# Cross attention of a fused block: projections laid over more steps, half of the query projections after the prologue, a new order of the prologue

## The edit

The projections of the next batch stand in 15 steps between (0, 5) and (3, 4), in a new order: three values, the keys of the first half, four values, the keys of the second half. The context of the next batch is loaded in two halves, its high parts are made in other steps, and its low parts before and after the queries of the last unit. The sums are inverted at step 5 in place of step 1. In the prologue only queries 0 to 3 are projected; 4 to 7 come in unit 0, from a second widened weight buffer. VectorE makes all four low parts of the first context and keeps the first two key columns before it splits the value weights. Bias blocks 1 and 2 are issued once the first four key projections are filled.

```diff
@@ -44,16 +44,19 @@
 NEAR = {0: [3, 4], 1: [5], 2: [6], 3: [7]}
 FAR = {5: [0, 1], 6: [2]}
 EXP_AT = {1: (0, 0), 2: (0, 1), 4: (1, 0), 5: (1, 1)}
-C_AT = {(0, 6): 0, (1, 0): 1, (1, 1): 2, (1, 2): 3}
+C_AT = {(0, 0): 0, (0, 3): 1, (0, 6): 2, (1, 0): 3}
 
 PROJECTIONS = [("k", 0, j) for j in range(NCOL)] + [("v", f) for f in range(TB)] + [("k", 1, j) for j in range(NCOL)]
-PROJECT_FROM = TB + 3
-PROJECT_AT = dict(zip([divmod(PROJECT_FROM + n, TB) for n in range(len(PROJECTIONS))], PROJECTIONS))
+NEXT_PROJECTIONS = ([("v", f) for f in range(3)] + [("k", 0, j) for j in range(NCOL)] + [("v", f) for f in range(3, TB)]
+                    + [("k", 1, j) for j in range(NCOL)])
+PROJECT_STEPS = [5, 6, 8, 9, 11, 12, 14, 15, 16, 18, 19, 21, 22, 24, 25]
+PROJECT_AT = dict(zip([divmod(n, TB) for n in PROJECT_STEPS], NEXT_PROJECTIONS))
 
 FIRST_AT = {f: [2 * (f - 4), 2 * (f - 4) + 1] for f in range(4, 4 + NCOL)}
 FIRST_EXP_AT = {6: [(0, 0), (0, 1)], 9: [(1, 0)], 10: [(1, 1)]}
 SECOND_AT = HALVES[1][0] // P // 2
-SUMS_AT, FOLD_AT, CT_AT = 1, 3, 5
+QUERIES_AT = {(0, 0): [4, 5], (0, 3): [6, 7]}
+SUMS_AT, FOLD_AT, CT_AT = 5, 3, 5
 
 
 NH, KV, DH = 32, 4, 64
@@ -175,7 +178,8 @@
     total = [sb(late, f"total{r}", [P, 2, 2]) for r in range(2)]
     inverse = [sb(late, f"inverse{r}", [P, 2]) for r in range(2)]
     stats, mv, std = sb(late, "q_stats", [P, NT, 6]), sb(late, "q_mv", [P, NT, 2]), sb(late, "q_std", [P, NT])
-    wq, wq_wide = sb(keep.starting, "wq", [P, KC, D]), sb(Region(probs_at, keep.late.end), "wq_wide", [P, KC, QH * D])
+    wq = sb(keep.starting, "wq", [P, KC, D])
+    wq_wide = [sb(where, f"wq_wide{r}", [P, KC, QH * D // 2]) for r, where in enumerate((Region(probs_at, keep.late.end), keep.starting))]
     xn, xnT = sb(keep.starting, "q_xn", [P, NT, D]), sb(keep.starting, "q_xnT", [P, KC, TOK])
 
     score_bank, turn_bank, proj_bank, out_bank = bank[0:2], bank[2:4], bank[4:6], bank[6:8]
@@ -204,7 +208,7 @@
 
     ONE, TWO = 1, 2
     STACK_PARTS = 3
-    QUERIES_FIRST, QUERIES_AFTER = 4, {1: [4, 5], 3: [6, 7]}
+    QUERIES_FIRST = NPAIR // 2
     FULL = 16 * STACK_PARTS
 
     def turn_of(b, a, f):
@@ -220,7 +224,7 @@
         return (b * KC + c) * NCOL + j
 
     def before_projection(b, event):
-        return b * len(PROJECTIONS) + PROJECTIONS.index(event)
+        return b * len(PROJECTIONS) + (NEXT_PROJECTIONS if b else PROJECTIONS).index(event)
 
     def projected(b, event):
 
@@ -230,7 +234,7 @@
         return proj_bank[before_projection(b, event) % 2]
 
     def queries_to(p):
-        return (turn_bank + score_bank)[p // 2][:, (p % 2) * TOK:(p % 2 + 1) * TOK]
+        return (turn_bank + proj_bank)[p // 2][:, (p % 2) * TOK:(p % 2 + 1) * TOK]
 
     def before_group(a, f):
         return (a, f - 1) if f else (a - 1, TB - 1)
@@ -247,11 +251,11 @@
     def sync(sp, meanwhile):
         chunked = lambda ap: ap.rearrange("(k p) n -> p k n", p=P)
 
-        def load_context(b):
+        def load_context(b, half):
             if b:
 
-                sp.wait_ge(p_filled, len(PROJECTIONS) * b)
-            for i, (k, cols) in enumerate(PARTS):
+                sp.wait_ge(p_filled, projected(b - 1, ("k", KC - 1, NCOL // 2 * (half + 1) - 1)))
+            for i, (k, cols) in list(enumerate(PARTS))[half * KC:(half + 1) * KC]:
                 sp.dma_start(raw_c[:, k, cols], dram["ctxT"][b, k, :, cols]).then_inc(c_loaded[i], 16)
 
         def stack_keys(u, i):
@@ -273,14 +277,17 @@
         sp.dma_start(x_all[:, :, :], dram["x"].rearrange("(t p) d -> p t d", p=P)).then_inc(x_loaded, 16)
         sp.dma_start(ident[:, :], dram["ident"]).then_inc(ident_loaded, 16)
         sp.dma_start(raw_wk[:, :, :], chunked(dram["wk"])).then_inc(wk_loaded, 16)
-        load_context(0)
+        load_context(0, 0)
+        load_context(0, 1)
         sp.dma_start(raw_wv[:, :, :], chunked(dram["wv"])).then_inc(wv_loaded, 16)
         load_bias(0)
-        load_bias(1)
-        load_bias(2)
         sp.dma_start(bo_x[:, :], dram["bo_x"]).then_inc(bo_loaded, 16)
         sp.dma_start(bv[:, :], dram["bv"]).then_inc(late_loaded, 16)
         sp.dma_start(fold[:, :, :], dram["fold"]).then_inc(late_loaded, 16)
+
+        sp.wait_ge(p_filled, projected(0, ("k", 0, NCOL - 1)))
+        load_bias(1)
+        load_bias(2)
         for u in range(2):
             for i in range(2):
                 stack_keys(u, i)
@@ -288,10 +295,12 @@
         load_bias(4)
         load_bias(5)
         for u in range(2, NU):
+            if u % NQ == 2 and u // NQ + 1 < B:
+                load_context(u // NQ + 1, 0)
             for i in range(2):
                 stack_keys(u, i)
             if u % NQ == 2 and u // NQ + 1 < B:
-                load_context(u // NQ + 1)
+                load_context(u // NQ + 1, 1)
             if u == 3:
                 load_bias(6)
                 load_bias(7)
@@ -299,9 +308,9 @@
 
     def gpsimd(pool):
         def context_low(b, i):
-            if b and i == 0:
-
-                pool.wait_ge(qs_ready, 2 * unit(b, 0))
+            if b and i % KC == 0:
+
+                pool.wait_ge(qs_ready, 2 * unit(b, 0) - (2 if i == 0 else 0))
             k, cols = PARTS[i]
             pool.wait_ge(c_high, 2 * KC * b + i + 1)
             nc.gpsimd.tensor_tensor(cT[1][:, k, cols], raw_c[:, k, cols], cT[0][:, k, cols].bitcast(F32),
@@ -317,7 +326,7 @@
             if b == 0:
                 pool.wait_ge(q_kept, 2 * a + 2)
 
-            pool.wait_ge(c_ready, 2 * KC * (b + 1))
+            pool.wait_ge(c_ready, 2 * KC * (b + 1) + (KC if a == NQ - 1 and b + 1 < B else 0))
             if u:
                 pool.wait_ge(qs_ready, 2 * u)
             for i in range(2):
@@ -336,8 +345,6 @@
         pool.wait_ge(stack_zeroed, 1)
         layer_norm_root(pool, nc, std, keep.minus_half, chain, std_ready)
 
-        pool.wait_ge(c_ready, 2 * KC - 1)
-        context_low(0, 2 * KC - 1)
         pool.wait_ge(mask_loaded, 16)
         stack_queries(0, 0)
         stack_queries(0, 1)
@@ -349,11 +356,13 @@
                                 bo_x[:, :].rearrange("p (a n) -> p a n", a=1).to_broadcast([P, NT, D]), ALU.add).then_inc(keep.bo_added, 1)
         for b in range(B):
             stack_queries(b, 2)
+            if b + 1 < B:
+                for i in range(KC):
+                    context_low(b + 1, i)
             stack_queries(b, 3)
             if b + 1 < B:
-                for i in range(2 * KC):
+                for i in range(KC, 2 * KC):
                     context_low(b + 1, i)
-            if b + 1 < B:
                 stack_queries(b + 1, 0)
                 stack_queries(b + 1, 1)
 
@@ -366,12 +375,15 @@
 
         def project(b, event):
             n = before_projection(b, event)
-            if event in (PROJECTIONS[0], PROJECTIONS[NCOL // 2]):
-
-                pe.wait_ge(c_ready, 2 * KC * b + KC * (1 + PROJECTIONS.index(event) // 2))
+            if event == (NEXT_PROJECTIONS if b else PROJECTIONS)[0]:
+                pe.wait_ge(c_ready, 2 * KC * b + KC)
+            if event == ("k", 0, NCOL // 2):
+                pe.wait_ge(c_ready, 2 * KC * (b + 1))
             if n >= 2:
 
                 pe.wait_ge(p_kept, n - 1)
+            if n in (len(PROJECTIONS), len(PROJECTIONS) + 1):
+                pe.wait_ge(q_kept, NPAIR)
             to = bank_of(b, event)
             if event[0] == "k":
                 c, (at, n) = event[1], COLS[event[2]]
@@ -385,8 +397,12 @@
 
         def project_queries(p):
 
+            r, at = divmod(p, QUERIES_FIRST)
+            if p == QUERIES_FIRST:
+                pe.wait_ge(wq_spread, 2 * KC)
+                pe.wait_ge(p_kept, len(PROJECTIONS))
             for k in range(KC):
-                last = nc.tensor.matmul(queries_to(p), wq_wide[:, k, p * P:(p + 1) * P], xnT[:, k, :],
+                last = nc.tensor.matmul(queries_to(p), wq_wide[r][:, k, at * P:(at + 1) * P], xnT[:, k, :],
                                         start=(k == 0), stop=(k == KC - 1))
             last.then_inc(q_filled, 1)
 
@@ -467,6 +483,8 @@
             u = unit(b, a)
             if f == CT_AT and u and a == 0:
                 turn_heads(b - 1)
+            for p in QUERIES_AT.get((a, f), []) if b == 0 else []:
+                project_queries(p)
             if b + 1 < B and (a, f) in PROJECT_AT:
                 project(b + 1, PROJECT_AT[a, f])
             if b + 1 == B:
@@ -504,13 +522,11 @@
         pe.wait_ge(w_step, 2)
         for event in PROJECTIONS[:NCOL]:
             project(0, event)
-            for p in QUERIES_AFTER.get(event[2], []):
-                project_queries(p)
         pe.wait_ge(w_step, 4)
         for f, event in enumerate(PROJECTIONS[NCOL:]):
             project(0, event)
             if f == min(FIRST_AT):
-                pe.wait_ge(q_kept, NPAIR)
+                pe.wait_ge(q_kept, QUERIES_FIRST)
             for m in FIRST_AT.get(f, []):
                 piece(0, 0, m)
 
@@ -591,6 +607,8 @@
                     keep_product((u - 1) // NQ, (u - 1) % NQ)
```

(17 more changed lines are left out.)

## What the kernel has to compute

```python
# x (32, 64, 256), ctx_1024 (32, 1601, 256), bias (1, 16, 64, 1601), all float32
q = einsum('bld,dhk->blhk', layernorm(x), wq) + bq    # 16 heads of 16
k = einsum('bld,dhk->blhk', ctx_1024, wk) + bk
v = einsum('bld,dhk->blhk', ctx_1024, wv) + bv
q = q / sqrt(16)
attn = softmax(einsum('bqhd,bkhd->bhqk', q, k) + bias)
x = x + einsum('bqhd,hdf->bqf', einsum('bhqk,bkhd->bqhd', attn, v), wo) + bo
```

## Baseline

| | |
|---|---|
| time, median of 3 runs | 382.93 us (382.88 to 384.11) |
| the profiled execution | 384.87 us |
| span of its slowest core (core 3) | 383.1 us |
| spans of the 8 cores | 378.2 to 383.1 us |
| TensorE matmuls (PE) busy | 359.2 us, 94% |
| VectorE (DVE) busy | 268.7 us, 70% |
| ScalarE (ACT) busy | 226.8 us, 59% |
| GpSimd (POOL) busy | 79.3 us, 21% |
| granted TensorE clock, 20 to 30 us | 0.81 |

### Its profile

One profiled execution on the slowest core, in us unless ns is written; L12 is line 12 of the kernel. 1 busy time (PEld: TensorE's weight loads), 2 busy tenths in 40 slices (PEclk: granted clock), 3 DMA queues, 4 the chain that ended last, 5 costly groups with the idle time before them and its releaser, 6 DMA issues.

```text
span 383.1 us, 8928 instructions; the slowest of 8 cores (378.2 to 383.1 us)
## 1 busy us (share of the span) xinstructions
PE 359.2 (94%) x3416; PEld 316.6 (83%) x3416; DVE 268.7 (70%) x695; ACT 226.8 (59%) x560; POOL 79.3 (21%) x129
## 2 busy tenths in 40 slices
PE   1999898999979999999998999999999999999997
PEld 0899567987769887699876887788889999999996
DVE  5736895767857678775878766557625879998871
ACT  3632686527785367863575746664844697666560
POOL 3350266202480222812124010100000000000000
PEclk9988999999999999999999999999999999999999
DMA  6947696431643305524059033600603966654000
GB/s 185 322 180 261 253 270 227 166 122 65 193 175 131 130 3 197 233 87 173 3 219 373 8 105 118 226 3 0 217 8 116 317 220 217 219 193 148 1 3 27
DMA packets 25818, 58.54 MB, mean 153 GB/s; under 512 B 4144, under 2 KB 16560, under 8 KB 25648
## 3 DMA queue, kind: packets, MB, share of 16 engines
q1 hardware_dynamic: 25072, 57.57, 43.6%
q10 hardware_dynamic: 704, 0.40, 0.4%
HBM read 38.01 MB, written 0.26 MB: 100 GB/s over the span
## 4 chain that ended last, share of the span: by engine, by line
PE 75%; SPq 7%; DMA 7%; DVE 4%; issue 3%; ACT 2%; POOL 0%; ACTq 0%; DVEq 0%; POOLq 0%
PE bank L364 17%; PE bank L1450 10%; PE bank L1411 10%; PE bank L415 8%; DMA stack<-KT_low 6%; SPq L266 6%; PE bank L435 5%; PE bank L908 5%; PE bank L973 4%; PE bank L401 3%; PE bank L389 2%; PE bank L1393 2%; PE bank L935 2%; SPq L255 2%; PE bank L1433 2%
## 5 line engine op out<-in xcount | busy, mean ns | idle before, releaser
L666 DVE CUSTOM_DVE_ANT_0 probs<-bank,bias 128x400 f32<-128x400 f32 (+2 forms) x128 | 70.8, 570 | 28.5 <-PE bank L401 27.1
L572 ACT ACTIVATE probs<-probs,neg_max 128x802 f32<-128x802 f32 x64 | 61.7, 965 | 23.4 <-DVE neg_max L671 23.3
L415 PE MATMUL bank<-ident,probs 128*128 128x128 f32 (+1 forms) x416 | 65.8, 280 | 2.5 <-ACT probs L572 2.5
L415 PEld LDWEIGHTS bank<-ident,probs 128*128 128x128 f32 (+1 forms) x416 | 46.7, 140 | 14.3 <-issue 7.7
L401 PE MATMUL bank<-stack,QS 128*128 128x400 f32 (+1 forms) x128 | 45.3, 389 | 4.0 <-DVE top L666 3.3
L540 ACT COPY PT<-bank 128x512 f32<-128x512 f32 x64 | 33.6, 525 | 23.5 <-PE bank L415 22.9
L435 PE MATMUL bank<-PT,V 128*32 128x128 f32 (+1 forms) x832 | 37.8, 280 | 2.5 <-ACT PT L540 2.5
L540 DVE COPY PT<-bank 128x512 f32<-128x512 f32 x48 | 32.9, 686 | 7.0 <-PE bank L415 6.9
L324 POOL TENSOR_TENSOR QS<-queries,pairmask 128x128 fp32r<-128x128 f32 x32 | 14.4, 472 | 108.6 <-PE bank L401 107.9
L435 PEld LDWEIGHTS bank<-PT,V 128*32 128x32 f32 (+1 forms) x832 | 20.3, 108 | 17.3 <-issue 12.3
L1491 ACT ACTIVATE h_raw<-bank,b 128x256 f32<-128x256 f32 x56 | 25.3, 541 | 15.4 <-PE bank L1411 15.4
(11 more groups left out here) (150 smaller groups left out, 856.7 us busy)
## 6 DMA issues: line engine op xcount, KB each, us to landing
raw_w<-in_w SPq DMA_DIRECT2D x16, 1024.0 KB, 7.0
stack<-KT_high SPq DMA_DIRECT2D x64, 200.2 KB, 2.4
stack<-KT_low SPq DMA_DIRECT2D x32, 200.2 KB, 2.4
bias<-in_bias SPq DMA_DIRECT2D x8, 800.5 KB, 10.8
raw_c<-in_ctxT SPq DMA_DIRECT2D x8, 401.0 KB, 6.4
raw_c<-in_ctxT SPq DMA_DIRECT2D x8, 400.0 KB, 7.6
a_wo<-in_a_wo SPq DMA_DIRECT2D x1, 2048.0 KB, 10.5
a_wq<-in_a_wq SPq DMA_DIRECT2D x1, 1536.0 KB, 8.9
```

Source lines behind the costliest of these rows:

```text
L415: last = nc.tensor.transpose(turn_bank[r][0:n, (t % 2) * D + i * P:(t % 2) * D + (i + 1) * P], probs[a % 2][:, i, t * P:t * P + n], ident[ ...
L572: nc.scalar.activation(probs[r][:, i, at:to], probs[r][:, i, at:to], ACT.Exp, bias=neg_max[r][:, i:i + 1], accum_out=total[r][:, i, half:h ...
L666: nc.vector.tensor_tensor_reduce(probs[r][:, i, at:at + n], score_bank[m % 2][:, 0:n], bias[:, 2 * a + i, at:at + n], 1.0, LOWEST, ALU.add ...
```

## Timing with the edit

The edit cost 2.0% of the run time.

The changed kernel takes 391.0 us, median of 4 runs (390.44 to 391.55), against 383.5 us for the kernel before beside it: ratio 1.0198, 95% interval 1.0159 to 1.0236. It is slower by 2.0%, where 378.8 us was forecast. (All ratios compare undisturbed executions only, so a ratio can differ a little from that of two medians.)

A forecast was written before the change was run, and what follows sets the result against it. TensorE was taken to bound the kernel in the cross attention. The sum was 382.9 - 3.8 (spreading) - 0.7 (prologue and queries) + 0.4 (later stack) = 378.8 us, range 374.5 to 383.2.

The forecast's parts named there:

- mostly hidden: Prologue: bias blocks 1 and 2 share the transfer queue with the first stacked keys; expected mostly hidden, no term in the sum.
- The later queries: Prologue: 1.73 + 2.10 us of query projections leave, +3.8 us returns in unit 0, partly in idle time; net -0.7 us.
- VectorE's part: Prologue: no longer splitting value weights ahead of first keys, it releases the keys' second half about 1.2 us sooner than 19.35 us.
- The spreading: Cross attention: next batch's fifteen projections over 21 steps instead of 15, each filling a wait; -3.8 us.
- the 7.6 us of idle time: Cross attention, 60 to 234 us: TensorE busy 166.4 of 174 us; about half of the idle rest can come back.
- The later stack: Takes 8.14 us to land and holds batch 1's first keys, wanted one step sooner; +0.4 us.
- The other side: Held blocks delay stacks and block 3 some 3 us, TensorE waits in unit 0, low context halves 0.5 us late: 386 us.

## Looking back

### Why the prediction was wrong

The changed kernel takes 391.0 us against 383.5 us, 2.0% more (ratio 1.0198), where 378.8 us was forecast.

**The main cause: transfers held back until nothing could hide them.** The prediction said that bias blocks 1 and 2 would share the queue with the first stacked keys and that this would be mostly hidden; its sum has no term for it. This is the step that failed first. Done alone in the old kernel, the holding costs 5.1 us (387.5 against 382.5 us, ratio 1.0134); undone alone in the changed kernel, it gives back 4.1 us (ratio 1.0198 becomes 1.0092). The blocks are 2 x 800 KB. In the old kernel they had moved by some 22 us; in the new one the DMA engines are nearly idle from 18 to 24 us (shares of 0.01, 0.00 and 0.06) and full from 30 us on, at 413 to 417 GB/s, with the bias blocks ahead of the copies of the keys that the scores and the next key projections wait for. TensorE stands still for 5.1 us on the slowest core, and for 2.5 to 5.2 us over the eight. The Trainium skill, DMA: Bandwidth & Descriptors, Specifications, gives a fabric ceiling of 435 GB/s; the 413 to 420 GB/s of these stretches agree with a pool of transfers that is full.

**Another order in the queue only moved the wait.** With the first stacks issued ahead of the held blocks the scores started at 28.0 us without a wait, and the kernel took 390.9 us, no better than the change's 391.0 us. The wait moved to the stacks of unit 1: on core 5 ScalarE waited 3.9 us for the last of them to land before it could overwrite the keys, and TensorE 4.4 us behind it; over the eight cores TensorE's wait was 4.0 to 5.2 us. So the idle stretch of the DMA engines was not given back by this reordering of what comes after it. An order with all four of these stacks ahead of the blocks was not tried.

**The stall is paid twice.** After TensorE had stood still, the granted clock was 0.50 (1.2 GHz) in place of 1.00 (2.4 GHz): in the changed kernel 0.50 at 34 to 36 us and 0.66 at 36 to 38 us, where matmuls of 256 columns started 0.21 us apart and not 0.12 us. These are figures of the slowest core. It stays at 0.50 for 3.4 us behind that wait; half of that, 1.7 us, is an estimate of what is lost besides the wait. The Trainium skill, TensorE: Matmul & The Clock Gate, What's actually happening, has these two levels and names idleness as what lowers the clock; the trace agrees on six of the eight cores, while cores 1 and 2, which stood still for 3.2 and 2.7 us, kept 1.00 behind that stop. The prediction had no term for this.

**The later queries were given the wrong sign.** The prediction let half of the query projections leave the prologue and come back in unit 0 partly in idle time, for -0.7 us together with VectorE's new order. VectorE's part held in part: the second half of the first keys, said to come 1.2 us sooner, starts 0.8 us sooner (18.5 against 19.2 us, medians over the cores), and with the queries moved but VectorE's old order it stays at 19.3 us. The sign of the whole did not hold. Measured, the later queries cost 2.0 us alone (ratio 1.0053), and putting them back in the changed kernel, once the bias blocks were back, gave 4.1 us (1.0092 to 0.9986). The 3.8 us that left the prologue shortened it by only 2.4 us, as other waits there took their place; in unit 0 the same sixteen matmuls come back, and ScalarE, which works in its order, stands still 3.64 and 1.45 us for their banks ahead of exponentials and context copies. TensorE then stops for 1.5 us on all eight cores where the context's high parts stand in the same steps as the queries, and for 0.7 us (core 5) where they do not; on four cores of the changed kernel a second stretch of 3.4 us at 0.50 follows.

**How far the causes add up.** Undone one after the other, 4.1 us for the blocks and 4.1 us for the queries leave 0.5 us less than the old kernel; that these make up the whole 7.6 us is so by the way they are counted. Each part of the change done alone in the old kernel is the better test: 5.1 us for the blocks, 2.0 us for the queries and -0.3 us for the spreading are 6.8 us. The 0.8 us that are missing lie within the intervals. VectorE's new order had no run of its own.

**The spreading does what was said, but is smaller.** The mechanism held, that fillers between the pieces of attention take idle time from TensorE: over the eight cores batches 1 and 2 together took 97.9 to 100.7 us before, and 97.4 to 97.8 us in every kernel with the spreading. But without it, in the old kernel with the held blocks alone, they took 97.9 to 98.1 us, so about 0.5 us is what it surely gives. The size did not: -3.8 us was forecast. In core 5, TensorE's idle time over these two batches was 3.2 us in 99.0 us before and 1.6 us in 97.6 us with the change less its held blocks and later queries, 1.4 us less time. The timed kernel with both put back was between 1.6 us faster and 0.5 us slower than the old one, with VectorE's new order in it. With the spreading, the context halves and their new places alone the ratio was 0.9991 (0.9914 to 1.0068), no measurable gain. The forecast let half of the 7.6 us of idle time of core 3, 60 to 234 us, come back. That core had the most of it, the others 4.7 to 5.9 us; with both parts put back every core still has 3.8 to 4.3 us. The waits that stay are of about the size that the forecast allowed, but there was less to win in a typical core.

**The later stack cost nothing.** The sum had 0.4 us for a later stack that holds the first keys of batch 1. In the changed kernel no engine waits for a stack between 42 and 240 us, where ScalarE had waited 1.0 to 4.2 us before.

**The other side was named, but priced too low and given too little.** The sentence on the strongest way to the other side had the held blocks push back the stacks by 3 us, with TensorE waiting in unit 0, and late low context halves, for 386 us, and the chance of slower was 0.14. The wait came earlier, ahead of the first scores, and was 5.1 us on the slowest core; behind 66 us no wait of TensorE for the low context shows there. A look at how full the DMA engines were in the old kernel would have warned: on core 5 their shares from 24 to 34 us are 0.38, 0.69, 0.53, 0.84 and 0.72, which leaves 3.7 us of 10 free, and 1.6 MB are an estimated 4 us at 400 GB/s.

### What to carry to other kernels

Before a load is held back, find the stretch of the trace into which it moves and add its bytes to what the DMA engines carry there; time in which they stand idle early is lost if they are full later, and here another order in the queue brought none of it back. Work that leaves a prologue for a stretch bound by the same engine is moved rather than hidden, and what copies its result out of the bank stands in another engine's order ahead of work that was on time; look there for what else was put into the same steps. Read a hole on several cores before its size goes into a sum. Price a stall of TensorE with the stretch at the lower clock that follows it.

### What the runs showed of the hardware

- Behind the stop ahead of the first scores the changed kernel has a granted clock of 0.50 for 3.4 us on cores 4, 5 and 6 and for 6.8 us on cores 0, 3 and 7; on core 3 it read 0.51 already while TensorE was still waiting, at 32 to 34 us. The length of the stop does not decide it alone: cores 4 and 6 stopped for 2.5 us, cores 1 and 2 for 3.2 and 2.7 us and kept 1.00.
- In the profiled execution of the kernel before, the granted clock was 0.81 for 15.1 us on cores 0 to 3 and for 5.1 us on cores 4 and 5, with TensorE of core 3 busy all the time from 20 to 34 us. None of the other seven traces has such a stretch, though TensorE was as busy from 18 to 24 us in core 5 of the kernel with bias blocks and queries put back. Matmuls of 256 columns started 0.133 us apart at 0.81 and 0.118 us apart at 1.00. What sets this level off stays open.
- The cores differ under the same program: the first scores of the changed kernel came at 30.2 to 31.1 us on four cores and at 34.0 to 35.1 us on the other four.
